# Two transformer-like blocks with MoE on one core: the stage between the MoEs unrolled and rebuilt, the norm phase reordered

### Which function is being tuned?

```python
x = L0_attn_x                                  # 8 x 1024 x 256
xn = layernorm(x)
x = x + ssm(xn, A, Bm, Cm, Dm, ln_w, ln_b, W_out, b_out) + moe0(xn, ...)
xn = layernorm(x)
return x + attn1(xn, w_qkv, w_o) + moe1(xn, wg, w1, b1, w2, b2)

def ssm(x, A, Bm, Cm, Dm, ...):                # a linear recurrence over 1024 positions
    h = A @ h + Bm * x_t;  y_t = Cm . h + Dm * x_t
    return x + gelu(layernorm(y) * ln_w + ln_b) @ W_out.T + b_out
def moe0(x, ...):                              # 8 experts of width 128, 2 chosen by sigmoid scores
    return sum_k w_k * (silu(x @ wg_e) * (x @ wu_e)) @ wd_e + silu(x @ sw_gate) * (x @ sw_up) @ sw_down
def attn1(x, w_qkv, w_o):                      # one head; the softmax runs over the axis of size 1,
    return broadcast(sum over positions of v) @ w_o.T        # so every weight is 1
def moe1(x, ...):                              # 8 experts of width 1024, top 2, 2048 places each
    topv, topi = top_k(softmax(x @ wg), 2)
    pos = running count of the chosen expert, all first choices before all second ones
    out = sum_k gate_k * (relu(disp_e @ w1_e + b1_e) @ w2_e + b2_e), 0 where pos >= 2048
```

### What does the change do?

**Norm phase.** The plan has ten chunks among the batches. Behind the last batch stand seven chunks, the ranks, nine chunks, then a step `slots` at which DVE finishes the slots, then 15 chunks. For chunks 10 to 25 ACT copies the u side too. Every second copy of transposed rows goes from ACT to DVE. Eight zero fills follow each load of x from the fourth batch on, and the remaining 28 come behind the last.

```diff
     if b < NB:
         plan.append(("stats", b, 0))
+    if b >= 2:
+        plan += [("turn", b - 2, 0), ("turn", b - 2, 1)]
     if 1 <= b <= NB:
         plan.append(("norm", b - 1, 0))
+    if b:
+        chunk()
     if b >= 3:
         plan.append(("cross", b - 3, 0))
+    if b < NB:
+        plan.append(("shift", b, 0))
     if b >= 2:
-        plan.append(("turn", b - 2, 0))
-    chunk()
+        plan += [("logit", b - 2, 0), ("turn", b - 2, 2), ("turn", b - 2, 3)]
     if 1 <= b <= NB:
         plan.append(("norm", b - 1, 1))
-    if b >= 2:
-        plan += [("turn", b - 2, 1), ("logit", b - 2, 0)]
-    if b < NB:
-        plan.append(("shift", b, 0))
-    chunk()
-    if b >= 2:
-        plan += [("turn", b - 2, 2), ("turn", b - 2, 3)]
-    chunk(b % 2)
+    if b == 1:
+        chunk()
     if b >= 2:
...
-while len(todo) > 10:
-    chunk()
-    plan.append(("route", 2, 0))
+alone = len(chunks) - len(todo)
+chunk(7)
 plan.append(("ranks", 0, 0))
+chunk(9)
+plan.append(("slots", 0, 0))
+shared = len(chunks) - len(todo)
 while todo:
     chunk()
     plan.append(("route", 2, 0))
+def u_on_act(n):
+    return alone <= n < shared
...
+            if b >= 3:
+                if b == 3:
+                    sp.wait_ge(sem("zeroed"), 2)
+                with sp.Fori(8 * (b - 3), 8 * (b - 2)) as j:
+                    sp.dma_start(disp_fill[:, ds(2 * j, 2), :], fill).then_inc(sem("filled0"), 16)
```

```diff
+    def end_shared(n):
+        pe.wait_ge(sem("hT4"), n + 1)
+        for a in range(4):
+            last = nc.tensor.matmul(out_bank(a), hT4[:, a * P:(a + 1) * P], sdn[:, :], start=False, stop=True, skip_group_check=True)
         last.then_inc(sem("o_ps"), 1)
...
+            for t in range(4):
+                last = nc.tensor.matmul(bank[7][t * QT:(t + 1) * QT, 0:P], wg1[:, k, :], nT[:, t // 2, k, (t % 2) * P:(t % 2 + 1) * P],
+                                        start=(k == 0), stop=(k == DK - 1), tile_position=(0, t * QT), skip_group_check=True)
+        last.then_inc(sem("lgT_ps"), 1)
...
+    def end_ranks(b):
+        pe.wait_ge(sem("mb1"), b + 1)
+        rk = bank[7][:, 0:2 * (TB + 1) * E].rearrange("p (k t e) -> p k t e", k=2, e=E)
+        nc.tensor.matmul(rk[:, :, 0:TB, :], tri[:, :], mb1[:, :, :, :], start=True, stop=False, skip_group_check=True)
+        for d in range(1, TB + 1):
+            last = nc.tensor.matmul(rk[:, :, d:TB + 1, :], ones_b[:, :], mb1[:, :, 0:TB + 1 - d, :], start=False, stop=(d == TB), skip_group_check=True)
+        last.then_inc(sem("rk_ps"), 1)
...
+    for n in range(2 * NB):
+        more = n + 1 < 2 * NB
+        b = (n - 3) // 2
+        end_out(n)
+        if n % 2 and b >= 0:
+            pe.wait_ge(sem("hT4"), n + 1)
+            end_val(b)
+        if more:
+            end_xT(n + 1)
+        if n % 2 and b >= 0:
+            end_ranks(b)
+        if n:
+            end_rows(n - 1, 0)
+        end_shared(n)
+        if n % 2 and b >= 0:
+            end_att(b)
+        if n:
+            end_rows(n - 1, 1)
+        if more:
+            end_zT(n + 1)
+        if n:
+            end_logits(n - 1)
+        if more:
+            end_gu(n + 1)
+        if n:
...
+    for n in range(2 * NB):
+        b = (n - 3) // 2
+        end_hidden(n)
+        end_experts(n)
+        if n % 2 and b >= 0:
+            end_slots(b)
+        end_sum(n)
+        stats(1, n)
+        if n + 2 < 2 * NB:
+            stats(0, n + 2)
+        if n % 2 == 0 and n:
+            end_tokens(n // 2 - 1)
+        shift(1, n)
+        if n + 2 < 2 * NB:
+            shift(0, n + 2)
+        if n % 2 and b >= 0:
+            end_attention(b)
+        if n % 2 == 0 and n:
+            end_choose(n // 2 - 1)
```

ACT, in the chunks and in the steps:

```diff
         act.wait_ge(sem("v_ps"), n + 1)
+        if u_on_act(n):
+            pu = bank[3 + 2 * (n % 2)][:, 0:gr * (m + HT)].rearrange("p (g w) -> p g w", g=gr)
+            nc.scalar.activation(ub[:, g:g + gr, P - 2 * m:P - m], pu[:, :, 0:m], ACT.Copy)
+            nc.scalar.activation(ub[:, g:g + gr, P:], pu[:, :, m:], ACT.Copy)
...
+    end_norm(0, 1)
+    for n in range(2 * NB):
+        more = n + 1 < 2 * NB
+        b = (n - 3) // 2
+        if more:
+            end_xT(n + 1)
+        if n % 2 and b >= 0:
+            end_vrep(b)
+        if n:
+            end_nT(n - 1, 0)
+        if n % 2 and b >= 0:
+            end_attr(b)
+        if n:
+            end_nT(n - 1, 1)
+        if more:
+            end_gelu(n + 1)
+        if n:
+            end_lt(n - 1)
+        if more:
+            end_silu(n + 1)
+        if n:
+            end_lg(n - 1)
+        end_norm(1, n)
+        if n + 2 < 2 * NB:
```

```diff
+        def store(b):
+            sp.wait_ge(sem("att_add"), b + 1)
+            sp.dma_start(o_v[b], yb[:, b * TB:(b + 1) * TB, :]).then_inc(sem("residual_out"), 16)
+        for n in range(2 * NB):
+            if n >= 2:
+                sp.wait_ge(sem("x1_sum"), n - 1)
+            sp.dma_start(xg[:, n % 2, :, :], x_h[n]).then_inc(sem(f"xg_in{n % 2}"), 16)
+            sp.dma_start(yl[:, n % 2, :, :, :], y_h[n]).then_inc(sem(f"yl_in{n % 2}"), 16)
+            if n >= 6 and n % 2 == 0:
+                store((n - 6) // 2)
+            if n == 13:
+                sp.wait_ge(sem("half_dispatched"), 16 * NT)
+                sp.dma_start(w1_raw[:, :, :], w1_v[0]).then_inc(sem("w1_first"), 16)
+                sp.dma_start(w2_raw[:, :, :], w2_v[0]).then_inc(sem("w2_first"), 16)
+        for b in range(NB - 3, NB):
+            store(b)
...
     for n in range(2 * NB):
-        pool.wait_ge(sem("xg_in"), 16 * (n + 1))
-        nc.gpsimd.tensor_tensor(xg[:, :, :], xg[:, :, :], xn[:, 4 * n:4 * n + 4, 0:D], ALU.add).then_inc(sem("xg_sum"), 1)
         if n + 1 < 2 * NB:
-            pows(0, n + 1)
-        if n >= 5:
-            put1((n - 5) // 2, (n - 5) % 2)
-        pows(1, n)
-    for n in range(2 * NB - 1, 2 * NB + 4):
-        put1((n - 4) // 2, n % 2)
-    pool.wait_ge(sem("dispatched1"), 16 * 2 * NT)
-    pool.sem_inc(sem("dispatch1_done"), 1)
+            rows_sum(n + 1)
+        if n % 2:
+            put1((n - 5) // 2, 12, 16)
+            if n == 2 * NB - 1:
+                put1((n - 3) // 2, 0, 2)
+            pows(1, n)
+            if n + 2 < 2 * NB:
+                pows(0, n + 2)
+            put1((n - 3) // 2, 2 if n == 2 * NB - 1 else 0, 4)
+        else:
+            put1((n - 4) // 2, 4, 8)
+            pows(1, n)
+            if n + 2 < 2 * NB:
+                pows(0, n + 2)
+            put1((n - 4) // 2, 8, 12)
+    put1(NB - 2, 4, 16)
+    put1(NB - 1, 0, 16)
```

619 lines of the change are left out of this document (287 added, 332 removed).

### What did one profiled run look like?

The page is one execution under the profiler, slowest core; times in us unless marked ns, Lnnn a source line. Parts: engine busy times, 40 slices in busy tenths (PEclk is TensorE's granted clock), DMA queues, the critical chain, the costliest instruction groups (busy, mean ns, idle before and its releaser), DMA issues.

```text
span 1794.2 us, 35907 instructions
## 1 busy us (share of the span) xinstructions
PE 1582.2 (88%) x11519; PEld 1342.5 (75%) x11520; DVE 1023.8 (57%) x2612; ACT 664.4 (37%) x1455; POOL 867.2 (48%) x793
## 2 busy tenths in 40 slices
PE   6677899699999688888873499999999999999996
PEld 6566888588887466666652399988999899999986
DVE  5328212154544456677656358585767677777763
ACT  4653113255554466666630122222232222222221
POOL 1101777355555213556556545454646454554532
PEclk9998669899999788888875599999999999999998
DMA  5792669655544222433327532323232232322211
GB/s 149 177 240 75 203 182 287 187 157 159 159 153 138 74 71 94 141 129 123 124 98 229 147 98 77 105 80 94 71 95 91 65 105 68 114 77 95 80 54 36
DMA packets 176119, 220.06 MB, mean 123 GB/s; under 512 B 30436, under 2 KB 142124, under 8 KB 176000
## 3 DMA queue, kind: packets, MB, share of 16 engines
q1 hardware_dynamic: 127728, 108.33, 22.1%
q0 software_dynamic: 35840, 101.45, 16.8%
q10 hardware_dynamic: 12432, 8.65, 1.6%
HBM read 124.75 MB, written 95.37 MB: 123 GB/s over the span
## 4 chain that ended last, share of the span: by engine, by line
PE 75%; POOL 9%; issue 6%; ACT 4%; DVE 3%; DMA 2%; ACTq 0%; SPq 0%; DVEq 0%; POOLq 0%
PE bank L1290 21%; PE bank L1277 20%; POOL dispatched L482 7%; PE bank L1100 7%; PE bank L1183 4%; PE bank L1114 3%; PE bank L952 3%; PE bank L1171 3%; PE bank L1203 2%; PE bank L1162 2%; POOL dispatched L519 2%; PE bank L1091 2%; PE bank L1265 2%; PE bank L1184 1%; PE bank L1181 1%
## 5 line engine op out<-in xcount | busy, mean ns | idle before, releaser
L878 ACT ACTIVATE hf<-bank,b1c 128x512 f32<-128x512 f32 x256 | 176.7, 690 | 546.1 <-PE bank L1277 453.3
L1290 PE MATMUL bank<-w2h,hTh 128*128 128x256 f32 x1024 | 292.3, 285 | 0.0
L1290 PE MATMUL bank<-w2h,hTl 128*128 128x256 f32 x1024 | 289.7, 283 | 0.0
L1290 PE MATMUL bank<-w2l,hTh 128*128 128x256 f32 x1024 | 289.7, 283 | 0.0
L1858 DVE TENSOR_TENSOR hTl<-hf,hTh 128x512 fp32r<-128x512 f32 x256 | 241.9, 945 | 8.8
L583 POOL DMA_INDIRECT out_dram<-fp,idxu x128 | 132.4, 1035 | 218.9 <-DVEq L1874 180.6
L1277 PE MATMUL bank<-fTh,w1h 128*128 128x512 f32 x512 | 207.0, 404 | 10.8 <-issue 4.6
L575 POOL DMA_INDIRECT fp<-out_dram,idxu x128 | 136.6, 1067 | 160.7 <-DVEq L1848 81.7
L1277 PE MATMUL bank<-fTl,w1h 128*128 128x512 f32 x512 | 204.0, 398 | 0.0
L1277 PE MATMUL bank<-fTh,w1l 128*128 128x512 f32 x512 | 203.2, 397 | 0.0
L1290 PEld LDWEIGHTS bank<-w2l,hTh 128*128 128x128 f32 x1024 | 196.5, 192 | 0.0
(11 more groups left out here) (297 smaller groups left out, 2930.0 us busy)
## 6 DMA issues: line engine op xcount, KB each, us to landing
dispatched<-zeros SPq DMA_DIRECT2D x68, 259.0 KB, 8.3
er<-dispatched SPq DMA_DIRECT2D x34, 518.0 KB, 3.7
fr<-dispatched SPq DMA_DIRECT2D x32, 518.0 KB, 3.8
th<-conv_kernels SPq DMA_DIRECT2D x32, 512.0 KB, 6.9
yl<-expert_rows SPq DMA_DIRECT2D x16, 1024.0 KB, 6.3
wr<-in_L_ffn_w_dram POOLq DMA_DIRECT2D x16, 1024.0 KB, 6.0
xg<-in_L_attn_x_dram SPq DMA_DIRECT2D x16, 512.0 KB, 4.0
out_dram<-yb ACTq DMA_DIRECT2D x8, 1024.0 KB, 8.9
```

Source lines behind the costliest of these rows:

```text
L878: nc.scalar.activation(hf[:, j % 2, :], bank[2 + j % 2][:, :], ACT.Relu, bias=b1c[:, ds(e, 1), j]).then_inc(sem("hf"), 1)
L1290: last = nc.tensor.matmul(o, x, y[:, r, j, :], start=(j == 0 and i == 0 and a % 2 == 0), stop=(j == HK - 1 and i == 2), skip_group_check=True)
```

### How long did it take before?

| | |
|---|---|
| median of 3 runs | 1792.36 us (1793.11, 1792.36, 1788.17) |
| profiled execution, its own time | 1795.91 us |
| its span | 1794.2 us |
| mean granted TensorE clock | 0.909 of full speed |
| TensorE busy (matmul) | 1582.2 us, 88% |
| TensorE weight loads busy | 1342.5 us, 75% |
| VectorE (DVE) busy | 1023.8 us, 57% |
| GpSimd (POOL) busy | 867.2 us, 48% |
| ScalarE (ACT) busy | 664.4 us, 37% |
| DMA | 220.06 MB, mean 123 GB/s |
| chain that ended last | PE 75%, POOL 9%, issue 6%, ACT 4%, DVE 3%, DMA 2% |

### What happened to the run time?

The kernel now needs 5.5% less time.

The changed kernel takes 1694.24 us (median of 4 runs, 1688.56 to 1696.52), the kernel before 1792.43: a ratio of 0.9452, 95% interval 0.9424 to 0.9480. The forecast was 1693.

What follows compares the result with a forecast made beforehand. It took TensorE to bound the second MoE and, at clock 0.83, to be busy for 254 of 287 in the steps. Terms -15, -4, -3, -45, -27, -6 make -100 from 1795.9: 1696, named as 1693 us; range 1668 to 1750.

Steps and rivals of the forecast that it cites:

- The gate: Before the first MoE: first expert transpose 12.5 after the convolution's last rows, not 16.4, for -4 us.
- The tail: Last residual sum to the second MoE's first product: 63 against 89.7, with fewer scatters left and weights loaded before; -27 us.
- the first block: Second MoE's first block: weight splitting moves ahead, DVE's split takes 0.7 not 4.92, TensorE doesn't stop; -6 us, between 0 and 9.
- The start of the steps: Ahead of the first transposes: a row copy and a shift beside GpSimd's row sum go, for -3 us.
- the steps: Between the MoEs: 15 intervals between residual sums fall from 20.47 to 17.5 each, for -45 us.
- DVE's sum: DVE's time per step: 13.4 now, attention +1.1, shorter slots -0.7, and 2.4 of waits between dependent operations: 16.2 us.
- rival 3: GpSimd sets the step, through slower scatters or an add holding it up: step 19, +30 us, 1723; chance 10%.
- A clock over 0.95: Sign in the steps: TensorE's clock over 0.95 with residual sums 17.5 apart; staying at 0.83 would show a step wrong.
- rival 2: TensorE's clock still falls once a step: 19.6 us a step, +32, 1725; chance 13%.
- the falls: Clock drops once a step before the change, put down to 8-column products between two waits, which the change removes.
- rival 5: TensorE stays at 1.2 GHz through the steps because of more narrow products: step 31, 1905 us, slower; chance 2%.
- The 15 at the last chunk: Norm phase and doubling: last chunk at 152 against 168.3, from fewer chunks among batches and shared row copies; -15 us.

Runs made afterwards that it cites:

- logits8: Changed kernel with the router's logits again as 8-column products straight into rows, at the place of the column-tiled ones, without the transpose and ACT copy behind them; 1691.58 us.
- logits_wait: Changed kernel with the column-tiled logits directly behind the router transposes, so TensorE waits for ACT's last nT copies every step; 1687.80 us.
- router_back: Changed kernel with the row sum on ACT and hT ahead of the expert choice, plus 8-column router logits directly behind ACT's copies; 1693.21 us.
- fills_last: Changed kernel with all 68 zero fills behind the loads of x, as before the change; 1683.48 us.

### Why was the prediction right, and where it was not?

**Right, by its own steps.** The statistics of the last batch start at 71.80 (72 predicted), behind loads and fills (252 GB/s over the first 94, 248 assumed); the rounds are 7.3 (7.5), the scores at 93.74 (95), the slots at 123.45 (121), the last chunk at 151.8 to 152.2 (152), and the convolution's last row 164.2 later (163). The scatter ends at 296, under the convolution. The gate is 10.3 behind the last row (12.5). The tail by parts: 4.8 to the end of the last power at 852.33, scatters until 895.54 = 43.2 (41), then 14.1 to the first product (17). TensorE doesn't stop in the first block: -5.4 (-6). The start of the steps went the right way, but -8.0 for -3 is only in part what was named: 2.9 lie in the first MoE, for which the prediction had no term, and 2.0 in the shift that stood beside the row sum (2.14 to 0.16). The stretch is 258.8 here and 260.4 to 262.6 in the twelve edits, so this profiled execution is also a lucky one. The 0.7 for an undisturbed split of DVE is 0.94 in the trace; it does not enter the sum.

**Right by number, wrong by mechanism: the steps.** 17.5 was predicted from TensorE's old step, with GpSimd at 16.9, TensorE at 16.5 and DVE at 16.2 behind it; measured is 17.5 with DVE alone, at 15.87 and 20.35. The step that failed is DVE's sum, 13.4 + 1.1 - 0.7 + 2.4 = 16.2: it took the old mean of 13.4, in which the expert sums take 480 ns each because with one `xg` they stand behind the row sum. The second `xg`, a part of the change, lets the next row sum run under them. 2.3 a step were missing; that something can hold up a row sum was named, the other way round, as belonging to rival 3, and it was priced at nothing in the sum. DVE's work came to 15.1 on the mean of the 15 intervals, not 13.8, and its waits to 2.4, as predicted. The steady steps are 18.1 long, not 17.5; two short ones at the start, 13.2 and 14.3, which the prediction didn't tell apart, made up for it.

**Wrong: what the clock does.** A clock over 0.95 was the mark of the forecast, 0.83 that of rival 2. It reads 0.93 over the stage, 1.00 in the short intervals and 0.80 to 1.00 in the long ones, where TensorE stopped for 0.8 to 3.9 until DVE's `hT`. The prediction put the falls down to narrow products between two waits. The products alone, and a wait alone, left it at 1.00 in the short intervals (logits8, logits_wait); both together, in router_back, brought it down in 8 of 15 intervals. And it didn't matter: with DVE in front, the clock had no price. Rivals 3 and 5 did not come: GpSimd has 6 and 5 idle in each interval, though its work held up DVE's.

**Right by number, wrong by share: the norm phase.** The 15 at the last chunk were credited to fewer chunks and to two row copies taken from ACT. The interleaved fills cost 9 at the statistics (fills_last), and what the order and the copies give together pays for it. That fewer chunks among the batches give the 15 is not borne out: with the old order and all else new the last chunk is at 153.6. Nor is it shown that the copies help: without them it is at 145.6, at the edge of the spread.

**Luck in the total.** The terms of the profiled executions sum to -107.3 against -100; the medians differ by 98.2. The agreement to 1.2 lies within the spread of runs (below).

### What carries over to other kernels?

When a second buffer unties two operations, ask what each will now run beside: GpSimd's row sum cost DVE next to nothing beside waits and statistics, and its full length beside sums with two SBUF inputs. An interval that keeps its length to 0.02 while the clock changes is not TensorE's, however busy TensorE reads. An interval cut at one engine's instructions can hold more or less of another's step; measure that engine's step at its own instructions. A forecast that hits the total should still be taken apart: the fills among the loads and the row sum under the expert sums both lost time here, and the kernel with them mended is 3% faster. And runs whose edit leaves a stage alone are the scale for what an edit of that stage does.
